# Holding GpSimd's casting weight loads back until wq has landed

## The edit

One line in GpSimd's program: after the layer norm steps it waits until wq has landed (the transfer adds 16 to `wq_ld`), and then issues loads 1 to 3, which bring units 2 to 7.

```diff
             for b in range(B):
                 rstd_of(b)
+            pool.wait_ge(wq_ld, 16)
             for i in range(1, 2 * EARLY):
                 fetch(i)
 
```

## What the kernel has to compute

```python
x = x + xattn(layernorm(x), ctx, ctx, mask, Wq, Wk, Wv, Wo)      # x (16,100,512), ctx (16,361,512)
x = x + ffn(layernorm(x), w_gate_up, w_proj)
# xattn: Q = query @ Wq; K, V = ctx @ Wk, ctx @ Wv  (16 query heads, 4 key heads of 32)
#        scores / sqrt(32) + slope * (key - query position), softmax, @ V, @ Wo
def ternary_quant(w_fp32, g=64):                                  # each 64 weights share a scale
    w = w_fp32.astype(bfloat16); w_g = w.reshape(-1, g)
    scale = clip(mean(abs(w_g)), 1e-08)
    return w + ((clip(round(w_g / scale), -1, 1) * scale).reshape(w.shape) - w)
# ffn: gate, up = split(x @ ternary_quant(w_gate_up).T)           # (4096,512)
#      h = rms_norm(silu(gate) * up);  h @ ternary_quant(w_proj).T  # (512,2048)
```

## The kernel as it stood

| | |
|---|---|
| median of 3 runs | 150.64 us (150.34 to 151.0) |
| profiled execution, time / span of its slowest core | 150.65 / 148.8 us |
| spans of the 8 cores | 144.1 to 148.8 us |
| busy: TensorE, VectorE, ScalarE, GpSimd | 76%, 73%, 53%, 26% of the span |
| chain of waits: TensorE, DMA, VectorE | 41%, 29%, 11% of the span |
| one wq load (1024 KB): issue to landing | 17.7 us |
| casting loads (512 KB written each, 12): issue to landing, median | 11.6 us |

### Profiler output for the unedited kernel

How to read it: one execution, slowest core, us unless ns; L and a number is a source line. 1 busy time by engine, 2 the same in 40 slices (tenths; PEclk the granted TensorE clock), 3 DMA queues, 4 the chain that set the end, 5 groups by cost and what they waited for, 6 DMA issues and landing times.

```text
span 148.8 us, 2072 instructions; the slowest of 8 cores (144.1 to 148.8 us)
## 1 busy us (share of the span) xinstructions
PE 113.2 (76%) x738; PEld 69.2 (47%) x738; DVE 108.6 (73%) x205; ACT 78.6 (53%) x122; POOL 38.7 (26%) x55
## 2 busy tenths in 40 slices
PE   0001969999197788898779899649969999999980
PEld 0000528988043333222221434127949788778740
DVE  0512676893678677997299787959996999999640
ACT  3004815566445645775694345549898895542200
POOL 3360000000010106049443412412224444242020
PEclk9999999999757655559986999955999999999999
DMA  3948999954669766929999999610744675776003
GB/s 94 153 67 256 270 229 261 220 172 73 178 99 232 235 126 77 174 35 119 196 207 207 207 209 205 109 31 3 123 82 71 118 128 97 125 123 114 0 0 110
DMA packets 11592, 20.58 MB, mean 138 GB/s; under 512 B 1381, under 2 KB 4516, under 8 KB 11326
## 3 DMA queue, kind: packets, MB, share of 16 engines
q0 software_dynamic: 7296, 13.29, 53.7%
q1 hardware_dynamic: 4286, 7.16, 16.8%
HBM read 18.49 MB, written 1.19 MB: 132 GB/s over the span
## 4 chain that ended last, share of the span: by engine, by line
PE 41%; DMA 29%; DVE 11%; SPq 8%; ACT 4%; issue 3%; POOL 1%; ACTq 0%; DVEq 0%
PE ps L708 18%; DMA wq_s<-in_wq 12%; PE ps L912 9%; DMA qst<-mrow 5%; DMA w_ffn<-qd 5%; DMA kst<-k_dram 4%; PE ps L701 4%; PE ps L802 4%; DMA k_dram<-kstage 3%; SPq L229 2%; ACT qs L365 2%; SPq L242 2%; PE ps L769 2%; DVE qd L505 1%; DVE mx L595 1%
## 5 line engine op out<-in xcount | busy, mean ns | idle before, releaser
L356 ACT ACTIVATE qa<-w_ffn 128x1024 bf16<-128x1024 bf16 x24 | 25.1, 1053 | 17.2 <-DMA w_ffn<-in_w_all 17.2
L365 ACT ACTIVATE qs<-ps 128x1024 bf16<-128x1024 f32 x24 | 24.5, 1022 | 14.2 <-PE ps L701 13.9
L701 PE MATMUL ps<-qa,block 128*128 128x512 bf16 x48 | 17.9, 461 | 18.3 <-ACT qa L356 14.2
L280 POOL DMA_DIRECT2D w_ffn<-qd x22 | 21.0, 1052 | 26.6 <-DVE qd L481 26.4
L274 POOL DMA_DIRECT2D w_ffn<-in_w_all x12 | 11.5, 963 | 51.9 <-DMA qst<-q_dram 30.9
L708 PE MATMUL ps<-ctx_s,w_ffn 128*128 128x200 f16 x256 | 24.6, 257 | 0.0
L708 PEld LDWEIGHTS ps<-ctx_s,w_ffn 128*128 128x128 bf16 x256 | 23.3, 102 | 2.4 <-issue 0.5
L505 DVE TENSOR_TENSOR qd<-qa,qs 128x1024 bf16<-128x1024 bf16 x24 | 16.4, 683 | 4.2 <-DMA w_ffn<-qd 4.1
L595 DVE TENSOR_REDUCE mx<-ps 100x2 f32<-100x722 f32 x16 | 13.9, 903 | 5.2 <-PE ps L769 5.0
L509 DVE TENSOR_TENSOR qd<-qd,qs 128x1024 bf16<-128x1024 bf16 x24 | 16.4, 682 | 0.0
L481 DVE TENSOR_TENSOR qd<-qd,w_ffn 128x1024 bf16<-128x1024 bf16 x24 | 16.4, 681 | 0.0
(11 more groups left out here) (67 smaller groups left out, 128.9 us busy)
## 6 DMA issues: line engine op xcount, KB each, us to landing
w_ffn<-in_w_all POOLq DMA_DIRECT2D x12, 512.0 KB, 11.6
w_ffn<-qd POOLq DMA_DIRECT2D x22, 256.0 KB, 7.0
ctx_s<-in_ctxT SPq DMA_DIRECT2D x2, 722.0 KB, 12.8
ctx_s<-ctx_s POOLq DMA_DIRECT2D x6, 200.0 KB, 3.1
wq_s<-in_wq SPq DMA_DIRECT2D x1, 1024.0 KB, 17.7
wo_s<-in_wo SPq DMA_DIRECT2D x1, 1024.0 KB, 7.9
qst<-q_dram SPq DMA_DIRECT2D x6, 100.0 KB, 4.1
kst<-k_dram SPq DMA_DIRECT2D x6, 90.2 KB, 4.5
```

The source lines that it names most:

```text
L280: pool.dma_start(w_ffn[:, u, :], qd[:, u % RING, :], accum_op=ALU.add).then_inc(w_acc[u % RING], 16)
L356: A(qa[:, u % RING, :], w_ffn[:, u, :], ACT.Abs, scale=2.0).then_inc(abs_done, 1)
L365: A(qs[:, u % RING, :], ps_scale, ACT.Copy).then_inc(scale_done, 1)
L701: last = nc.tensor.matmul(ps[:, e, :], block64[:, :], qa[:, u % RING, e * 512:(e + 1) * 512], start=True, stop=True)
```

## Measured

The edit cost 3.7% of the run time.

| | before | after |
|---|---|---|
| median | 150.82 us (150.34 to 151.2) | 156.36 us (155.24 to 157.36) |
| ratio to before, 95% interval | 1 | 1.037 (1.028 to 1.046) |
| profiled execution, time / span of its slowest core | 150.65 / 148.8 us | 155.68 / 153.8 us |

The account below looks back on a forecast made before the run. Data transfers were taken to decide the first 30 us while engines wait; load 1's later start costs about 1.0 us, of which 0.8 us arrives, giving 151.4 us, range 149.2 to 153.4.

Parts of the forecast that it names:

- the price of that delay: Middle of the query product: unit 2's scale matmuls start about 1.0 us later than 25.45 us, shifting the second half.
- Two arrivals gate the same product, and the change trades one against the other: Query product: wq gates its start, unit 2's scale its second half; the arrivals lie only 1.2 us apart.
- loads 2 and 3 would not matter: Loads behind load 1: they follow with less competition than before and should meet ScalarE's 30 us need.
- Without the casting loads wq lands near 18.5 us, 4 us sooner: Ahead of wq: other loads than load 0 took 4.8 us; without them wq lands near 18.5 us.
- Load 1 takes 6.9 us, unit 2 arrives near 25.4: Load 1 starts about 18.5 instead of 7.63 us, takes the quickest landing's 6.9 us; unit 2 is sized by 26.4.
- The shift of the second half, about 1.0 us, is all there is to pay: Second half of the query product, and all that follows in line, shift by about 1.0 us.
- Hardly any slack takes up a delay on the way to the end: From the query product to the end: nearly unbroken chain of waits, no slack takes up the delay fully; 0.8 us arrives.

## Looking back

### Why the prediction was wrong

The main cause: the middle of the query product needs load 1, a casting load with the weights of units 2 and 3, and the change issues load 1 only when wq has landed. The product's second half then started 4.55 us later on core 5 (30.73 against 26.18 us), and after TensorE's wait it ran at the low clock, 1.68 us longer. The step that failed is the price of that delay: the forecast had the second half start 1.0 us later and put the clock at nothing. Of the 3.4 us by which unit 2 came later than forecast on core 5 (28.8 against 25.4), 2.1 are the later issue, as wq landed later than forecast, and 1.3 the load itself.

With load 1 alone issued ahead of the wait, and loads 2 and 3 still behind it, the kernel took 0.993 (0.977 to 1.010) of its time before instead of 1.037. With the wait kept and the quantization of units 2 and 3 moved behind the queries and keys on all engines, it took 1.003 (0.990 to 1.015).

Point by point:

- *Two arrivals gate the same product, and the change trades one against the other.* Right, and likewise that loads 2 and 3 would not matter: with only those two held back the loss was gone, and in the changed kernel ScalarE did not wait for unit 4. But the change could give wq little except by taking it from load 1. When wq landed in the kernel before (core 1, 22.6 us), the casting queue had moved 1.09 MB, and loads 0 and 1 are 0.52 MB each; and with loads 2 and 3 alone held back wq landed as late as before, at 21.2 against 21.3 us averaged over the cores.
- *Without the casting loads wq lands near 18.5 us, 4 us sooner.* Too early: 20.0 us on core 1, from which the forecast was worked out, and 20.3 on core 5, 2.6 sooner on both. This step gave nearly all the transfer time that came free to wq. And of the 2.6 us the product could use only about half: its first half started at 21.57 us on core 5, when the keys of batch 0 were done, 1.36 sooner than before. wv and the second context block took their share, and neither was waited for: on core 5 wv took 11.3 instead of 17.9 us from issue to landing, the second context block 6.7 instead of 11.7. The Trainium skill, "DMA: Bandwidth & Descriptors", section "Issuing engines are not separate DMA queues", says that transfers started by different engines run on the same 16 transfer engines and interleave; the trace agrees, by these two landings.
- *Load 1 takes 6.9 us, unit 2 arrives near 25.4.* It took 8.2 us on core 5, and 5.7 to 8.2 over the cores. 6.9 was the quickest landing of a load issued singly, but this one has loads 2 and 3 right behind it: from 20.4 to 29 us the casting queue of core 5 moved 0.83 MB, where load 1 is 0.52. When loads 2 and 3 were held until load 1 had landed, it took 5.4 to 6.4 instead of 7.4 to 8.2 us on the four cores that issue it late, but 6.1 to 7.7 instead of 5.7 to 6.3 on the other four; so this cause of the 1.3 us is seen on the late cores alone. What the forecast's 6.9 us does hold is the load's start-up, which the windows of core 5 after the change show (the last two numbers of a row are the busy share of the transfer engines and GB/s written):

```profile
core 5: us, PE busy (x) PEld busy (x) DVE busy (x) ACT busy (x) POOL busy (x), PEclk, DMA share, GB/s
21.00:22.00 1.00, 1.00 (x6) 0.77 (x5) 0.97 (x3) 0.22 (x1) 1.00 (x2) 1.00 0.71 252
22.00:23.00 1.00, 1.00 (x8) 1.00 (x7) 0.96 (x5) 0.34 (x1) 0.85 (x2) 1.00 0.25 86
23.00:24.00 1.00, 1.00 (x8) 1.00 (x7) 1.00 (x4) 0.00 (x0) 0.00 (x0) 1.00 0.62 54
24.00:25.00 1.00, 0.44 (x3) 0.14 (x1) 0.97 (x2) 0.00 (x0) 0.00 (x0) 1.00 1.10 170
...
27.00:28.00 1.00, 0.00 (x0) 0.00 (x0) 0.00 (x0) 0.00 (x0) 0.00 (x0) 0.66 0.92 125
28.00:29.00 1.00, 0.00 (x0) 0.00 (x0) 0.00 (x0) 0.20 (x1) 0.00 (x0) 0.50 1.07 199
```

  The other loads have nearly run dry, the casting loads issued from 20.61 us have moved 0.05 MB by 24.0, and the engines stand at 0.25 and 0.62 of their time for two microseconds. In the kernel before, the same two windows on core 5 have 1.11 and 1.02. The load that took 6.9 us had such a start too (core 1, 0.05 MB in the first 3.0 us after its issue), so the start-up is not part of the 1.3 us on top. But the wait turned a start-up that other transfers had covered into one that TensorE waits for.
- *The shift of the second half, about 1.0 us, is all there is to pay.* The shift was 4.55 us on core 5, and a term was left out, the clock. The same windows show it, in the column PEclk: TensorE's last products end in the window from 24 us, the granted clock reads 0.66 from 27 and 0.50 from 28, the 1.2 GHz level, and the second half takes 4.55 instead of 2.87 us. With eight needless products filling TensorE's wait it took 2.87 on all eight cores. That kernel took 154.55 us, ratio 1.016 (1.009 to 1.024); as the change, measured a second time, had runs from 154.53 to 158.82 us, what the clock is worth at the kernel's end stays open. The Trainium skill, "TensorE: Matmul & The Clock Gate", Part 1, has the array at 1.2 GHz when it has been idle and at 2.4 when busy; the trace agrees, on these rows.
- *Hardly any slack takes up a delay on the way to the end.* Right for this delay: of the 6.1 us at the staged queries 5.3 were left at the last step on core 5. The forecast let 0.8 us arrive of 1.0; nearly the same share of 6.1 arrived. The size at the start was wrong, not the passage.

The sum on core 5: 4.55 (load 1 late) + 1.68 (clock) = 6.2 us at the end of the product, about 0.9 taken up on the way, 5.3 at the last step. The spans of the two profiled executions differ by 5.0 us (153.8 against 148.8, each of its slowest core), the medians by 5.5.

### What to carry to other kernels

Before a load is held back in favour of another, look up what needs each of them first: two inputs that gate the same operation belong side by side in the queue, and an operand needed 3 us later can't wait for the first to land, since its whole transfer time then stands behind the other's. Look up, too, whose bytes the competing traffic is: here it was the very load that the next step needs. Transfer time set free goes to all transfers under way, also to those that nobody waits for. Count a new wait of TensorE twice: for its length, and for the slower clock that can follow it.

### What the runs showed that was not expected

- With loads 2 and 3 alone held back, wq still landed at 22.4 us on the slowest core, as before, and averaged over the cores at 21.2 against 21.3: two of the three competing loads taken away gave wq nothing. They had hardly begun to move by then: 1.09 MB had passed the casting queue of core 1, and loads 0 and 1 make 1.04 of it if the queue serves them first.
- Alone on the transfer engines, the casting loads wrote 125 to 170 GB/s (24 to 28 us, core 5) at full busy share, where the mixture before the change wrote 207 to 242 GB/s in the same windows. Their rate is not fixed: from 28 to 33 us they wrote 0.90 MB, 180 GB/s, with 97% of the engines' time. By bytes written they are the slow kind of transfer here: in the mixture (24 to 29 us, core 5) 0.58 MB of theirs took 68% of the engines' time, 0.54 MB of the others 34%.
- wq's sooner landing was worth nothing that is seen even without the wait for load 1. With the quantization of units 2 and 3 moved behind the queries and keys, holding loads 1 to 3 brought wq 2.8 us forward on average over the cores, and the kernel took 1.003 (0.990 to 1.015) of the time before with the wait and 1.006 (0.995 to 1.016) without it.
- The length of TensorE's wait does not alone decide the clock of what follows. On core 4 of the changed kernel, where the first half ended at 21.5 us and unit 2 was sized at 23.6, the second half took 4.39 us; on core 7 in the second profile of the same kernel, after a first half that ended at 21.4 us and a sizing that ended near 24.7, it took 2.87.
